# Moving one attention pass of the first fourteen tiles from VectorE to GpSimd

**Profile.** The page is one execution under the profiler, slowest core; times in us unless marked ns, Lnnn a source line. Parts: engine busy times, 40 slices in busy tenths (PEclk is TensorE's granted clock), DMA queues, the critical chain, the costliest instruction groups (busy, mean ns, idle before and its releaser), DMA issues.

```text
span 347.5 us, 7224 instructions
## 1 busy us (share of the span) xinstructions
PE 269.1 (77%) x1618; PEld 204.0 (59%) x1618; DVE 254.7 (73%) x1037; ACT 201.2 (58%) x533; POOL 178.1 (51%) x173
## 2 busy tenths in 40 slices
PE   4998958989997797987589978899999999930000
PEld 1554645668785465765458757687777778820000
DVE  0557769998849999999836767867776777620794
ACT  2657765575667586757545565455555565520266
POOL 0596850000073754275553047777777777773720
PEclk9999999999999999999857999999999999985555
DMA  7940000000013511011134311134444311113935
GB/s 221 355 140 2 0 1 1 2 0 3 0 45 88 229 33 39 10 48 32 40 94 110 87 49 47 56 116 118 113 113 118 103 41 50 47 48 102 373 101 151
DMA packets 26077, 28.87 MB, mean 83 GB/s; under 512 B 5029, under 2 KB 20647, under 8 KB 25652
## 3 DMA queue, kind: packets, MB, share of 16 engines
q1 hardware_dynamic: 20196, 17.28, 16.8%
q0 software_dynamic: 4848, 10.60, 9.4%
q10 hardware_dynamic: 992, 0.53, 0.6%
HBM read 17.27 MB, written 11.58 MB: 83 GB/s over the span
## 4 chain that ended last, share of the span: by engine, by line
PE 38%; DVE 23%; issue 16%; POOL 10%; ACT 7%; DMA 3%; SPq 1%; DVEq 0%; ACTq 0%; POOLq 0%
PE PS L547 6%; PE PS L527 6%; POOL spare L1319 5%; PE PS L529 4%; PE PS L528 4%; PE PS L454 3%; PE PS L536 3%; POOL spare L1323 3%; DVE pr L896 2%; PE PS L517 2%; POOL expert_out L1359 2%; DVE hh L1128 2%; DVE pr L889 2%; PE PS L441 1%; DMA kT<-expert_out 1%
## 5 line engine op out<-in xcount | busy, mean ns | idle before, releaser
L1346 POOL DMA_INDIRECT buckets<-rows,posi x64 | 64.5, 1008 | 108.3 <-DVE posi L1022 73.6
L1128 DVE TENSOR_TENSOR hh<-PS,sg 128x256 f32<-128x256 f32 x71 | 30.1, 424 | 30.4 <-ACT sg L745 28.4
L745 ACT ACTIVATE sg<-PS 128x256 f32<-128x256 f32 x71 | 27.2, 384 | 41.7 <-PE PS L529 41.2
L547 PE MATMUL PS<-wdn,hT 128*128 x284 | 44.0, 278 | 0.7 <-DVE sil L1147 0.6
L1359 POOL DMA_INDIRECT expert_out<-sil,xg x39 | 38.2, 981 | 11.9 <-issue 9.8
L454 PE MATMUL PS<-vp,pT 128*128 128x128 f32 x288 | 39.2, 282 | 4.2 <-DVE xres L908 3.5
L527 PE MATMUL PS<-spare,xgl 128*128 x71 | 35.7, 503 | 6.3 <-DVE hh L1128 5.4
L429 PE MATMUL PS<-kT,qT 128*128 128x512 f32 (+3 forms) x96 | 36.8, 493 | 3.5 <-ACT kT L636 2.7
L454 PEld LDWEIGHTS PS<-vp,pT 128*128 128x128 f32 x288 | 35.2, 194 | 6.3 <-issue 5.1
L547 PEld LDWEIGHTS PS<-wdn,hT 128*128 128x128 f32 x284 | 37.7, 193 | 1.3 <-issue 1.3
L1359 POOL DMA_INDIRECT expert_out<-pr,ex x32 | 31.5, 983 | 9.8 <-issue 7.0
(11 more groups left out here) (180 smaller groups left out, 630.6 us busy)
## 6 DMA issues: line engine op xcount, KB each, us to landing
xg<-buckets SPq DMA_DIRECT2D x39, 65.5 KB, 2.0
ex<-buckets SPq DMA_DIRECT2D x32, 65.5 KB, 2.0
xres<-in_mu POOLq DMA_DIRECT2D x1, 2048.0 KB, 12.3
wup<-in_wupT SPq DMA_DIRECT2D x1, 2048.0 KB, 8.3
qT<-expert_out SPq DMA_DIRECT2D x8, 256.0 KB, 5.3
kT<-expert_out SPq DMA_DIRECT2D x8, 256.0 KB, 5.8
out<-kT SPq DMA_DIRECT2D x8, 256.0 KB, 2.3
wup<-in_muT SPq DMA_DIRECT2D x1, 1024.0 KB, 9.3
```

Source lines behind the costliest of these rows:

```text
L547: last = mm(PS[:, 4, 0:D], hT[:, j % 2, k * P:(k + 1) * P], wdn[:, bass.ds(e * HIDDEN + k * D, D)], start=k == 0, stop=k == 1)
L745: ac(sg[:, j % 2, :], PS[:, 1 + j % 2, HIDDEN:2 * HIDDEN], ACT.Silu).then_inc(S_si, 1)
L1128: tt(hh[:, j % 2, :], PS[:, 1 + j % 2, 0:HIDDEN], sg[:, j % 2, :], ALU.mult).then_inc(S_h, 1)
L1346: gp.indirect_dma_start(buckets, bass.IndirectOffsetOnAxis(ap=posi[:, g % SLOTS, k, t:t + 1], axis=0), rows[:, g % SLOTS, t, k, :], None). ...
```

**Timings so far.**

| | us |
|---|---|
| median of 3 runs | 349.16 |
| lowest and highest | 348.89, 350.81 |
| the profiled execution | 349.39 |
| span of its trace | 347.5 |
| busy: PE, DVE, ACT, POOL | 269.1, 254.7, 201.2, 178.1 |

**Reference program.**

```python
scores = einsum('bnd,bmd->bnm', q, k) / sqrt(D)
scores = where(causal_mask, -inf, scores)
topk_v, topk_i = top_k(scores, 8)
sparse = full_like(scores, -inf).at[..., topk_i].set(topk_v)
attn   = softmax(sparse, axis=-1)
glob   = einsum('bnm,bmd->bnd', attn, v)
```

**Modification.**

`probs` of tiles 0 to 13 moves from DVE to POOL, where it is two instructions: a comparison with the marker that writes 1 or 0 over the copy of the scores, and, once the exponentials are there, a product with them. DVE did both in one instruction, and still does for tiles 14 to 31; before its first one it waits for all of POOL's. On POOL the 14 tiles stand between the sums of the windowed MLP and the first transfer to the experts.

```diff
+POOL_PROBS = 14
@@ VectorE
             def probs(u):
                 w, s = W[u], u % 3
+                if u == POOL_PROBS:
+                    dve.wait_ge(S_pr, POOL_PROBS)
                 dve.wait_ge(S_mt, u + 1)
                 dve.wait_ge(S_ex, u + 1)
                 stt(pr[:, s, 0:w], pr[:, s, 0:w], TAKEN / 2, ex[:, s, 0:w], ALU.is_lt, ALU.mult).then_inc(S_pr, 1)
...
-                if u < TILES:
+                if POOL_PROBS <= u < TILES:
                     probs(u)
@@ GpSimd
             gp.tensor_scalar(wr[:], wr[:], cols[:, 3:4], 1.0, ALU.mult, ALU.mult).then_inc(S_wrs, 1)
 
+            def probs(u):
+                w, s = W[u], u % 3
+                pool.wait_ge(S_mt, u + 1)
+                gp.tensor_scalar(pr[:, s, 0:w], pr[:, s, 0:w], TAKEN / 2, None, ALU.is_lt).then_inc(S_chosen, 1)
+                pool.wait_ge(S_chosen, u + 1)
+                pool.wait_ge(S_ex, u + 1)
+                gp.tensor_tensor(pr[:, s, 0:w], pr[:, s, 0:w], ex[:, s, 0:w], ALU.mult).then_inc(S_pr, 1)
+
+            for u in range(POOL_PROBS):
+                probs(u)
+
             pool.wait_ge(S_c, 16 * CLOADS)
             def send(g):
```

More of the change, by code:

```diff
@@ L181, in build @@
         S_sc = sem("scores_made"); S_top = sem("top8_found"); S_nb = sem("neg_max_made")
-        S_ex = sem("exp_made"); S_ls = sem("exp_sum_made"); S_mt = sem("top8_taken"); S_pr = sem("probs_made")
+        S_ex = sem("exp_made"); S_ls = sem("exp_sum_made"); S_mt = sem("top8_taken"); S_chosen = sem("top8_marked"); S_pr = sem("probs_made")
         S_tp = sem("probs_transposed"); S_ts = sem("probs_T_stored"); S_pv = sem("attention_out_made")
```

**Outcome.** Change in run time: +1.2%.

The changed kernel took 352.84 us (median of 4 runs, 352.64 to 356.02) against 349.02 us beside it: a ratio of 1.0119, with an interval of 1.0080 to 1.0159. It is slower by 1.2%, clear of the noise. The profiled execution took 352.64 us, its span is 350.8 us (before: 349.39 and 347.5).

The account below looks back on a forecast made before the run. DVE sets the pace with PE close behind; with DVE relieved, PE becomes the bound. About 2.4 of PE's 3.94 us idle would be won: 349.2 - 2.4 = 346.8 us, range 344.6 to 351.2.

Parts of the forecast that it names:

- The room for a gain: In four attention stretches, PE's idle time of 3.94 us is all that can be won once DVE is faster.
- POOL's price: A full tile costs POOL about 3.7 us with two waits, under the 4 to 4.5 us it takes now.
- The products: POOL's two-source passes for 14 tiles, 8,832 columns, take about 21.5 us.
- a win up to 84 us reaches the end: Later stages are unchanged, and what is won by 84 us should reach the end, as PE sets the pace from there.
- this way to a slower time: Comparison costs as much as product, 4.9 us per full tile; 384 to 1024 column tiles POOL-bound; about 352 us; slower: 0.21.

**Why the prediction was wrong.**

It forecast 346.8 us, faster; the kernel took 352.84 us against 349.02, 1.2% slower (0.8 to 1.6%). The main cause is that POOL needs 5.2 us for the pass of a full tile, more than the 3.6 to 4.7 us that a step of the attention took, so that POOL became the engine that the others wait for. (Delays below are those of DVE's match, which marks a tile's eight highest scores, counted from the match of the first tile. Some runs carry six extra matmuls, which keep PE at work in a gap of 2.7 us before the first scores, so that its granted clock stays at 1.00, 2.4 GHz; the kernel before with them took 350.83 us, a ratio of 1.0032, and is what these runs are compared with.)

**The room for a gain was judged rightly.** The prediction took PE's idle time between 47 and 96 us, 3.94 us, as what can be won. With the pass left out on every engine, the match of the fifteenth tile came 4.6 us sooner, somewhat more than that, PE was busy 24.0 of 24 us from 60 to 84 us, and the kernel took 345.98 us against 349.39. The time that DVE spends on the pass does count here.

**The step that failed is POOL's price.** The prediction put a full tile at 3.7 us, by assuming for the comparison half of the product's time per column: about 1.3 us at 1024 columns. It measured 2.77 us, more than the product (2.35 us). The products, at 21.3 us for fourteen tiles, were sized right (21.5 forecast); the comparisons took 25.0 us. That one source is cheaper than two was an assumption without a row behind it: the only row of such an instruction, on 8 columns (0.27 us), shows nothing of the slope. The Trainium skill says in "GPSIMD Engine Reference", section 4.1 (Engine selection), that one-input operations run there at roughly line rate. The trace does not agree: the comparison cost 2.50 ns a column, DVE's instruction 1.04, and the measurement decides.

**What follows from 5.2 us.** With the clock held at full speed the small tiles still won: the sixth tile's match came 1.1 us sooner. From the fourth tile on POOL ran without a gap, PE waited for it at six tiles in a row, 4.3 us in all, and at the twelfth tile the win had become a loss of 2.0 us. With only every other tile on POOL, so that it had two steps for each, the loss was gone: 350.50 us, a ratio of 1.0033, where the kernel before with the same extra matmuls has 1.0032, and 0.47 us of the 3.7 us at the fifteenth tile. A cost in proportion to the passes moved would have left half of that loss, so POOL's time per tile against the step, and not the move as such, made most of the loss. That it won nothing either shows the other side: a full tile had its probabilities 6.1 us after POOL started on it there, and PE waited for POOL at three of the seven tiles, 1.4 us in all. Whether that wait is all that kept the win away was not tested.

**What the prediction did not see: the two engines hold each other up.** DVE operations on 8 columns, with two sources in SBUF, took 1.65 and 1.39 us instead of 0.13 and 0.17 and ended within 0.02 us of POOL's product. The one of 1.39 us stands in DVE's queue ahead of the thirteenth tile's match. With POOL doing only the first eleven tiles that one took 0.17 us again, and the delay at the fifteenth tile fell from 3.7 to 2.05 us; the kernel took 352.45 us (ratio 1.0063; with fourteen tiles and the same matmuls 1.0118, and the intervals overlap). How much of these 1.7 us is DVE's standstill and how much POOL's own time in these three tiles was not separated. The Trainium skill says in "SBUF — State Buffer", section "Who interferes with whom", that a DVE instruction with two SBUF inputs contends with a POOL instruction that reads SBUF. Its section "Summary: rules for kernel authors" adds that the second one to issue is blocked until the first finishes. The trace agrees for the product, and in the run with every other tile also the other way round (POOL's comparison took 3.66 instead of 2.77 us behind DVE's pass). It does not agree for the comparison: DVE's operation begun 0.09 us after one ended 0.97 us later, 1.7 us before the comparison did.

**The rest of the first trace is the clock.** Its delay at the fifteenth tile was 5.8 us; 2.05 of them came from a granted clock of 0.50 (1.2 GHz) between 48 and 54 us. PE had idled 2.7 us up to 45.9 us and had then worked on until the clock fell; the kernel before has the same gap, without a fall in its trace. With the six matmuls in the gap the clock stayed at 1.00 and 3.7 us were left. In a second trace of the changed kernel the low clock came earlier and cost little: 4.05 us at the fifteenth tile, and 351.51 us. So this part belongs to the execution and not to the change. Nor does it explain the measured time: with the clock held the changed kernel took 353.86 us, a ratio of 1.0118, against 1.0119 without the matmuls. How often either kernel falls into it was not measured.

**That a win up to 84 us reaches the end held only in part.** Its reason, that PE sets the pace from there, does not hold: from 100 to 160 us of the kernel before DVE is busy 56.25 of 60 us and PE 50.37. In the first trace 5.0 us late at the end of the attention became 3.3 us in the span. Both kernels started the expert stage at a granted clock of 0.50 (1.2 GHz) and were back at 1.00 at about 187 us, which is earlier in the work for the changed kernel: its delay fell from 5.4 us at the stage's first gated product to 3.5 us. That the clock made all of this difference is read from one trace of each and was not tested. From 204 us on POOL's indirect transfers, nearly without a gap, carried on what was left, 3.5 us there and 3.3 at the end.

**The chances.** The prediction named just this way to a slower time: a comparison as dear as the product, 4.9 us for a full tile, PE waiting in each, about 352 us. Its mechanism was the one that came, but that its time was hit within 1 us is in part luck: it knew neither of DVE's standstill, which came on top, nor of the delay that was made up again in the expert stage. It had a chance of 0.21 for want of a row on the comparison. The limit for it (a step of about 4.2 us, less 2.36 for the product) lies inside the bounds of 0.27 and 2.36 us that the prediction gave its price, so the range should have reached further up; and the measured 2.77 us lies above even the upper bound.

**What to carry to other kernels.**

Before a pass moves to an idle engine, its time there for one tile must be set against the step of the pipeline, not against that engine's idle total: POOL had 47 us of idle time for 46 us of work and still lost. An instruction that becomes two must have both priced from rows of the same operation and width; here the one-source form was the dearer one. And small operations on the engine that is to be relieved can be held by the other one's passes over SBUF (1.65 us instead of 0.13): look at their durations in the new trace first.

**What was not expected of the hardware.**

POOL's comparison with a constant cost 2.50 ns a column, more than its product of two tensors (2.10). DVE operations of 0.13 to 0.17 us took up to 1.65 us behind a POOL product and 0.97 us behind a POOL comparison; with every other tile on POOL one with a single source took 1.00 us instead of 0.17. The granted clock fell at different places in two executions of the same kernel, at about 47.2 us in one and 46 us in the other.
